# Level 0 of a wavelet convolution on half-array matmuls alone: half blocks of 64 pixels in two crossed phases

**Trace summary.** One profiled execution on the slowest core, in us unless ns is written; L12 is line 12 of the kernel. 1 busy time (PEld: TensorE's weight loads), 2 busy tenths in 40 slices (PEclk: granted clock), 3 DMA queues, 4 the chain that ended last, 5 costly groups with the idle time before them and its releaser, 6 DMA issues.

```text
span 1894.5 us, 92764 instructions
## 1 busy us (share of the span) xinstructions
PE 1786.4 (94%) x41696; PEld 1659.9 (88%) x41696; DVE 1485.2 (78%) x2790; ACT 1013.6 (54%) x1584; POOL 961.1 (51%) x966
## 2 busy tenths in 40 slices
PE   0898999999999999999999999999999999999997
PEld 0787888999989988988999999999999899999996
DVE  7777777788878877877888878888878788788864
ACT  7466675455545554545555555555555555555552
POOL 0254445464646454554545555554546465555545
PEclk9999999999999999999999999999999999999999
DMA  7677777767666766676676667767677667766643
GB/s 150 157 221 224 221 214 205 210 182 206 194 190 191 207 173 198 188 211 177 184 203 192 200 194 196 204 189 203 195 204 197 201 196 201 196 196 198 197 126 111
DMA packets 149080, 364.77 MB, mean 193 GB/s; under 512 B 24800, under 2 KB 61664, under 8 KB 148000
## 3 DMA queue, kind: packets, MB, share of 16 engines
q1 hardware_dynamic: 148688, 358.86, 67.1%
HBM read 194.56 MB, written 164.20 MB: 189 GB/s over the span
## 4 chain that ended last, share of the span: by engine, by line
POOL 38%; issue 37%; PE 22%; DMA 1%; DVE 1%; SPq 0%; DVEq 0%; POOLq 0%; ACT 0%
POOL X L352 30%; PE O L729 13%; POOL N L343 8%; PE A L729 4%; PE S L722 3%; PE S L742 1%; DMA table<-XHL 1%; PE S L754 0%; DVE XHL L544 0%; DMA TW<-table 0%; DMA out<-X 0%; DVE X L696 0%; POOL XHL L360 0%; DMA XN<-in_base_scale 0%; DVE XN L522 0%
## 5 line engine op out<-in xcount | busy, mean ns | idle before, releaser
L729 PE MATMUL O<-TW,XHL 128*128 128x192 f16 (+3 forms) x24192 | 1155.3, 217 | 24.6 <-issue 16.2
L729 PEld LDWEIGHTS O<-TW,XHL 64*128 64x128 f16 (+1 forms) x24192 | 1014.9, 96 | 102.5 <-issue 65.4
L352 POOL TENSOR_TENSOR X<-X,N 112x448 f32<-112x448 f32 x762 | 763.3, 1041 | 7.5
L343 POOL TENSOR_TENSOR N<-N 112x448 f32<-112x448 f32 x192 | 194.2, 1032 | 885.2 <-ACT N L436 885.2
L592 DVE TENSOR_TENSOR XHL<-S,XHL 128x448 f16<-128x448 f32 x672 | 395.0, 619 | 240.4 <-ACT XHL L399 239.9
L399 ACT ACTIVATE XHL<-S 128x448 f16<-128x448 f32 x672 | 335.0, 541 | 381.2 <-PE S L722 305.6
L615 DVE SCALAR_TENSOR_TENSOR X<-O,X 112x896 f32<-112x896 f32 (+2 forms) x480 | 481.7, 1004 | 71.3 <-PE O L729 67.7
L551 DVE BATCH_NORM_STATS2 ST<-X 112x6 f32<-112x448 f32 x768 | 440.4, 614 | 30.3 <-DMA X<-in_x 28.2
L729 PE MATMUL A<-TW,XH 64*128 64x80 f16 (+5 forms) x8256 | 399.7, 198 | 11.0 <-issue 11.0
L423 ACT ACTIVATE XN<-X,NB,RG 112x1024 f32<-112x1024 f32 (+1 forms) x288 | 386.9, 1376 | 1.3 <-DVE SQ L587 1.3
L729 PE MATMUL A<-TW,XL 64*128 64x96 f16 (+6 forms) x4128 | 368.8, 199 | 5.4 <-issue 5.2
(11 more groups left out here) (58 smaller groups left out, 330.9 us busy)
## 6 DMA issues: line engine op xcount, KB each, us to landing
X<-in_x SPq DMA_DIRECT2D x384, 392.0 KB
out<-X SPq DMA_DIRECT2D x384, 392.0 KB
TW<-table SPq DMA_DIRECT2D x384, 72.0 KB
TW<-table SPq DMA_DIRECT2D x384, 30.0 KB
table<-EC SPq DMA_DIRECT2D x6, 720.0 KB, 5.9
table<-EC SPq DMA_DIRECT2D x4, 600.0 KB, 5.5
table<-EC SPq DMA_DIRECT2D x2, 735.0 KB, 6.5
table<-X SPq DMA_DIRECT2D x1, 579.0 KB, 14.6
```

What stands on the lines that cost most here:

```text
L343: op = nc.gpsimd.tensor_tensor(v, v, n, ALU.add)
L352: op = nc.gpsimd.tensor_tensor(v, v, n, ALU.add)
L729: op = nc.tensor.matmul(bank, lhs, rhs, start=not begun[0], stop=True, skip_group_check=True)
```

**Timings so far.**

| what | before |
|---|---|
| median of 3 runs | 1913.69 us (1912.77 to 1921.07) |
| profiled execution, its own time | 1896.92 us |
| its span | 1894.5 us |
| TensorE matmul busy | 1786.4 us (94%) |
| VectorE busy | 1485.2 us (78%) |
| ScalarE busy | 1013.6 us (54%) |
| GpSimd busy | 961.1 us (51%) |
| 900 to 1100 us: TensorE / VectorE / ScalarE busy | 197.41 / 163.15 / 105.98 us of 200 |
| granted TensorE clock, mean | 0.992 of full speed |
| matmuls in level 0 (O<-TW,XHL) | 24192 |
| mean `final` on VectorE | 1004 ns |

**Task.**

```python
cur = gn(x)                            # mean and variance over 3 channels of an image
for i in range(3):
    co = haar2d(cur)                   # four bands of half the size
    cur = co[:, :, 0]
    coeffs[i] = dwconv5x5(co, wconv_w[i]) * wscale[i]
next_ll = 0
for i in reversed(range(3)):
    co = coeffs[i].at[:, :, 0].add(next_ll)
    next_ll = ihaar2d(co)
out = x + dwconv5x5(gn(x), base_w) * base_scale + base_b + next_ll
```

**Modification.** A block's 128 pixels are put in another order, so that the left 8 columns of the block lie on partitions 0 to 63 and the right 8 columns on 64 to 127. All of level 0 is then done with matmuls on half the array: `first` adds the left halves to bank 0 while the right halves are added to bank 1, `second` crosses them. In each phase a half block has three matmuls a product, one over the 8 rows of its own strip or its neighbour (128 columns) and two over 4 rows (64 columns). `own`, `outer` and `inner` go. A table entry is 16 columns wide and not 24, and level 0 has 16 entries instead of 32. ScalarE's normalising, which writes the new order, is two instructions (one per 8 rows) where it was one; the orders of work on TensorE, ScalarE and VectorE are rearranged. Cut to its core:

```diff
-    PX = PATCH * 2 * 24
+    PX0, PX = PATCH * 2 * 16, PATCH * 2 * 24
-        TW0 = sb("TW0", [128, 2, 16 * 48], f16)
+        TW0 = sb("TW0", [128, 2, 16 * 32], f16)
-                    src = bass.AP(table[0], ch * TABLE[0], [[PX, 32], [1, PX]])
-                    sp.dma_start(TW0[32 * r2:32 * r2 + 32, b, 2 * r2 * 48:2 * r2 * 48 + PX], src).then_inc(tw_in[b], 16)
+                    src = bass.AP(table[0], ch * TABLE[0], [[0, 2], [PX0, 16], [1, PX0]])
+                    sp.dma_start(TW0[r2:128:4, b, 2 * r2 * 32:2 * r2 * 32 + PX0], src).then_inc(tw_in[b], 16)
...
             def normalise(ch, n):
-                src = X[0:P, ch % SLOTS, :].rearrange("p (r j c) -> p j r c", r=R, c=16)[:, j0:j1, :, :]
-                dst = XN[0:P, j0 * 256:j1 * 256].rearrange("p (j r c) -> p j r c", r=R, c=16)
-                nc.scalar.activation(dst, src, ACT.Identity, scale=RG[0:P, 0:1], bias=NB[0:P, 0:1]).then_inc(norm_done, 1)
+                for row in range(2):
+                    src = X[0:P, ch % SLOTS, row * 8 * W:(row + 1) * 8 * W].rearrange("p (a b w) -> p a b w", b=2, w=W)
+                    dst = XN[0:P, row * 8 * W:(row + 1) * 8 * W].rearrange("p (w b a) -> p a b w", b=2, a=4)
+                    op = nc.scalar.activation(dst[:, :, :, 16 * j0:16 * j1], src[:, :, :, 16 * j0:16 * j1], ACT.Identity,
+                                              scale=RG[0:P, 0:1], bias=NB[0:P, 0:1])
+                op.then_inc(norm_done, 1)
...
                     high_1(ch, h)
                 if more:
                     normalise(ch + 1, 0)
+                    normalise(ch + 1, 1)
                 high_2(ch)
                 if more:
-                    normalise(ch + 1, 1)
                     normalise(ch + 1, 2)
...
+                final(ch, 0)
+                if stats:
+                    chan_stats(ch + 4, 4, 5)
                 for h in range(2):
                     low_1(ch, h)
-                final(ch, 0)
+                final(ch, 1)
+                final(ch, 2)
                 if stats:
-                    chan_stats(ch + 4, 4, 6)
+                    chan_stats(ch + 4, 5, 6)
                 low_2(ch)
...
+            LEFT, RIGHT = slice(0, 64), slice(64, 128)
+            def weights_0(ch, half, r0, r1, part, c0, c1):
+                return TW0[half, ch % 2, :].rearrange("p (r a c) -> p r a c", a=2, c=16)[:, r0:r1, part, c0:c1]
+            PIECES_0 = (((0, (0, 8), (4, 12), SHIFT), (1, (4, 8), (0, 4), SHIFT), (1, (0, 4), (12, 16), 0)),
+                        ((1, (0, 8), (4, 12), SHIFT), (0, (0, 4), (12, 16), SHIFT), (0, (4, 8), (0, 4), 2 * SHIFT)))
+            def half_products(ch, v, side, b, begun):
                 e0, e1 = REACH[v]
+                bank = bank_view(O[pair(ch, v)][b], 8, e1 - e0)
+                half = RIGHT if side else LEFT
                 for j in range(*BLOCKS[v]):
+                    c = 16 * j + 8 * side
+                    a0, a1 = max(c - 4, e0), min(c + 12, e1)
                     for part, wp in PRODUCTS:
+                        for row, (r0, r1), (w0, w1), shift in PIECES_0[b]:
+                            lhs = (XL if part else XH)[half, ch % 2, 4 * (j // 2) + 2 * row + j % 2, shift:shift + 128]
+                            yield add(bank[:, r0:r1, a0 - e0:a1 - e0], lhs,
+                                      weights_0(ch, half, w0, w1, wp, a0 - c + 4, a1 - c + 4), begun[b])
+            def first(ch, v, begun):
+                left, right = side_by_side(half_products(ch, v, 0, 0, begun), half_products(ch, v, 1, 1, begun))
+                left.then_inc(top_done, 1)
+                right.then_inc(bottom_done, 1)
+            def second(ch, v, begun):
+                wait(pe, top_done, at(6, ch, FIRSTS[v]))
+                wait(pe, bottom_done, at(6, ch, FIRSTS[v]))
+                return side_by_side(half_products(ch, v, 0, 1, begun), half_products(ch, v, 1, 0, begun))[1]
...
-                outer(ch, 0, begun[0])
+                first(ch, 0, begun[0])
                 if ch > 0:
                     outer_1(ch - 1)
-                inner(ch, 0, begun[0])
+                second(ch, 0, begun[0]).then_inc(o_done, 1)
+                wait(pe, fin, at(UNITS, ch, 0))
+                first(ch, 1, begun[1])
                 haar_1(ch)
-                own(ch, 0, begun[0]).then_inc(o_done, 1)
-                wait(pe, fin, at(UNITS, ch, 0))
-                own(ch, 1, begun[1])
+                wait(pe, fin, at(UNITS, ch, 1))
+                first(ch, 2, begun[2])
+                second(ch, 1, begun[1]).then_inc(o_done, 1)
+                second(ch, 2, begun[2]).then_inc(o_done, 1)
                 haar_2(ch)
...
+                wait(pe, fin, at(UNITS, ch, 2))
+                first(ch, 3, begun[3])
                 if more:
                     transposes(ch + 1, 0)
                     transposes(ch + 1, 1)
```

More of the change, by code:

```diff
@@ L34, in build @@
     EPS = 1e-5
-    PX = PATCH * 2 * 24
+    PX0, PX = PATCH * 2 * 16, PATCH * 2 * 24
     EDGE = 2 * 48
     FIRST, PIECES = 16, 4
-    STRIP = 8
-    STRIPS = 32 // STRIP
+    STRIPS = 4
     PXE = PX + EDGE
@@ L102, in build @@
         BWf, WSf, BSf, ZZf = carve(25), carve(LV * 4), carve(1), carve(LV * 4 * PATCH * PATCH)
-        EA = XHL[0:C, :, :, :, :].rearrange("p a b n m -> p (a b n m)")[:, 0:32 * PX]
+        EA = XHL[0:C, :, :, :, :].rearrange("p a b n m -> p (a b n m)")[:, 0:16 * PX0]
         EB = X[0:C, 3:6, :].rearrange("p s n -> p (s n)").bitcast(f16)[:, 0:32 * PXE + EDGE]
         PLACE = (EA, EB, EC)
-        ENTRY = (PX, PXE, PXE)
-        TABLE = (32 * PX, 32 * PXE + EDGE, 32 * PXE + EDGE)
+        ENTRIES = (16, 32, 32)
+        ENTRY = (PX0, PXE, PXE)
+        TABLE = (16 * PX0, 32 * PXE + EDGE, 32 * PXE + EDGE)
         table = [nc.dram_tensor(f"table{lv}", [C, TABLE[lv]], f16, kind="Internal") for lv in range(LV)]
@@ L183, in s_bank, with spread_places @@
             return S[S_OF[f"t{g}"]]
-        def spread_places(lv, tile, entries=range(32)):
-            for entry in entries:
-                rp, c = (entry // 16, entry % 16) if lv == 0 else (entry // 8 % 2, 8 * (entry // 16) + entry % 8)
+        def spread_places(lv, tile, entries=None):
+            for entry in entries or range(ENTRIES[lv]):
+                rp, c = (entry % 2, entry // 2) if lv == 0 else (entry // 8 % 2, 8 * (entry // 16) + entry % 8)
                 c2, q = c // 2, 2 * rp + c % 2
-                src = ZP[:, lv, PATCH * q:PATCH * q + PATCH, :, 14 - 2 * c2:38 - 2 * c2]
+                px, cols = (PX, 24) if lv else (PX0, 16)
+                src = ZP[:, lv, PATCH * q:PATCH * q + PATCH, :, 14 - 2 * c2:14 + cols - 2 * c2]
                 place = entry * ENTRY[lv] + (EDGE if lv else 0)
-                yield tile[:, place:place + PX].rearrange("p (n a b) -> p n a b", a=2, b=24), src
+                yield tile[:, place:place + px].rearrange("p (n a b) -> p n a b", a=2, b=cols), src
         def strip_leaving(ch):
@@ L207, in strip_spread, with strip_entries @@
             return (1 - n // STRIPS, n % STRIPS) if 0 <= n < 2 * STRIPS else None
-        def strip_entries(k):
-            return range(STRIP * k, STRIP * k + STRIP)
+        def strip_entries(lv, k):
+            n = ENTRIES[lv] // STRIPS
+            return range(n * k, n * k + n)
         @block.sync
@@ L292, in store_strip @@
                     sp.wait_ge(strip_ready, (1 - lv) * STRIPS + k + 1)
-                n0, n1 = STRIP * k * ENTRY[lv], STRIP * (k + 1) * ENTRY[lv]
+                entries = strip_entries(lv, k)
+                n0, n1 = entries[0] * ENTRY[lv], (entries[-1] + 1) * ENTRY[lv]
                 if lv > 0 and k == STRIPS - 1:
@@ L441, in root, with spread_strip @@
                 nc.scalar.activation(SQ[0:P, 1:2], SQ[0:P, 0:1], ACT.Sqrt).then_inc(root_done, 1)
-            def spread_strip(lv, k, n0, n1):
+            def spread_strip(lv, k, third):
                 for gone in range(k + 1) if lv == 0 else (k,):
                     act.wait_ge(strip_out[gone], (2 - lv) * 16)
-                for dst, src in spread_places(lv, EC, strip_entries(k)[n0:n1]):
+                entries = strip_entries(lv, k)
+                n0, n1 = (third * len(entries) + 2) // 3, ((third + 1) * len(entries) + 2) // 3
+                for dst, src in spread_places(lv, EC, entries[n0:n1]):
                     op = nc.scalar.activation(dst, src, ACT.Copy)
@@ L480, in _ @@
                 if strip is not None:
-                    spread_strip(*strip, 0, 3)
+                    spread_strip(*strip, 0)
                 n2_out(ch)
@@ L486, in _ @@
                 if strip is not None:
-                    spread_strip(*strip, 3, 6)
+                    spread_strip(*strip, 1)
                 if more:
@@ L490, in _ @@
                 if strip is not None:
-                    spread_strip(*strip, 6, STRIP).then_inc(strip_ready, 1)
+                    spread_strip(*strip, 2).then_inc(strip_ready, 1)
                 if ch % GC == 1 and not past_end(ch + 2):
```

(51 more changed lines are left out.)

**Forecast.** TensorE was taken as the bound, busy for 197.41 of 200 us. Level 0 was to save 80 us, about half given back (some 20 us issue stops, 20 to 35 us `low_2`), for 1868 us, range 1828 to 1930.

**After the run.** Slower: a run takes 25.6% more time than it did.

The changed kernel takes 2403.19 us (median of four runs, 2387.25 to 2413.64) and the kernel before 1913.23 us: a ratio of 1.256, with a 95% interval of 1.251 to 1.262. It is slower by a quarter; 1868 us was forecast. The profiled execution took 2401.78 us, with a span of 2400.0 us.

What follows compares the result with a forecast made beforehand.

Steps and rivals of the forecast that it cites:

- The pace of the short pairs: Level 0 on TensorE: a step of three half-array pairs costs 116 ns in place of 126, 0.85 us less a channel.
- The stops that are called issue: TensorE's stops of up to 2.4 us: if they grow with level 0's doubled instructions, some 20 us return.
- The way to the other side: Level 0's denser stream can't be issued at 30 ns a pair; at 43 ns about 2040 us, half that 1975; slower 0.20.
- 80 us less: Level 0 on TensorE: each channel 0.85 us shorter, 80 us over 96 channels.
- 40 to 55 us given back: About half the gain: some 20 us from issue stops and 20 to 35 us from TensorE waiting on `low_2`.
- VectorE and ScalarE: `low_2` behind two finals makes TensorE wait 20 to 35 us; ScalarE's two scattered-write instructions got no price, being 54% busy.

**Why the prediction was wrong.**

**The main cause.** The change doubles level 0's matmuls and weight loads, and TensorE then uses its instructions up faster than they are brought. They come in packets of 256, at the fastest about every 3.5 us (5% of the spacings in the changed kernel are under 3.47 us), some 73 per us; the new level 0 wants 102 per us. No second block is in store: at none of 513 block edges had the packet of the block after it landed. TensorE therefore stands for 454 us at the edges of such blocks, where it stood for 48. Shown twice over: with the two short matmuls of each phase put together, at the same columns though with other rows of the table, the stops in level 0 fell from 314 to 52 us and the kernel took 2132.29 us in place of 2403.19; with the kernel before cut into as many matmuls as the changed one and nothing else changed, these stops rose from 16 to 264 us and it took 2472.11 us in place of 1913.23, some 75 us of it array time that the cut itself adds.

The Trainium skill, "Runtime: NRT & Kernel Launch", section "Instruction fetch mechanics", says that instructions are refilled in blocks of 16 KiB, 256 instructions, and that the cost of crossing a block is mostly hidden. By the first the traces agree: 520 packets with 8.52 MB are 16.4 KB each, and the stops lie at the edges of blocks of 256. By the second they don't: 454 us weren't hidden, and the measurement decides.

**What bounds the kernel.** The prediction took TensorE for the bound. Right: it was busy for 197 of 200 us before. What was missed is that its array and its supply of instructions are two different limits.

**The pace of the short pairs.** A channel has 84 steps, each one whole-array matmul and a pair before (126 ns) and three half-array pairs now. The new step was estimated at 116 ns, from three 64-column pairs in a row (30 ns each) and 56 ns taken for a pair of 128 columns. Right: an unbroken stretch of 27 steps shows 118 ns, a gain of 8 ns x 84 x 96, about 64 us. Over the whole run, at the full clock and without gaps of over 300 ns, it is 120.5 ns for 126.7, 50 us. The gain is there, and it is lost in the stops.

**The stops that are called issue.** This is the step that failed. The prediction saw these stops, in which TensorE waits for nothing that the profile shows, and priced their growth at some 20 us, as if they rose in proportion to the number of instructions. On the level 0 matmuls alone they rose from 16 to 314 us. What counts is not the number but how fast a block of 256 is gone through: of the 211 blocks that took under 3 us 207 ended in a stop, of the 49 that took over 5 us only 8, and before no block took under 3 us. The numbers to see that were in the trace of before: its instruction packets came 3.86 us apart at the fastest (5%) and 5.20 in the median, and 43 of its 51 gaps already stood at a block's edge.

**The clock.** The prediction gave it no term. The granted clock fell to 1.2 GHz for 187 us of the run (32 before), and a pair then took 75 ns in place of 39. Behind the first 100 us each of the 46 falls had a stop of over 1 us shortly before it, though most of the 214 stops of that length were not followed by one. At twice the time for the same work, the 155 us more at the lower clock cost at most 78 us.

**The sum.** The prediction's own terms don't add up to its figure: 80 us less and 40 to 55 us given back make 1874 to 1889 us, not 1868. This slip is small beside the miss. The traces give 406 us more at the blocks' edges, 39 us more in other gaps of over 300 ns (61 against 22, mostly waits ahead of the transposes), at most 78 us by the clock, less 64 us by the shorter level 0, at most 459 us; the profiled executions differ by 505 us (2400.0 against 1894.5). The other 46 us or more lie in shorter waits: the gain of level 0 was 50 us and not 64, and the transposes and haar matmuls took 81 ns from start to start in place of 76, some 28 us. What makes these short waits was not traced.

**The way to the other side.** The prediction named what could make the kernel slower, a stream too dense to be issued for microseconds on end, but with the wrong mechanism (a slower pace of each short pair, 43 ns) and the wrong price, 2040 us for 2403. The pace holds; the stream breaks off.

**VectorE and ScalarE.** The prediction gave 20 to 35 us to `low_2`, the low part of level 2, as it now stands behind two finals. The transposes waited 2.0 us for it in the changed kernel, and 30 us for their own low parts, which wait for ScalarE. With the short matmuls merged they waited 49 us for `low_2`, but with the old normalising put back as well and the two finals still ahead, 2.2 us: the wait came with the normalising and not with the finals. ScalarE was passed over as only 54% busy. Its scattered writes take 1303 ns for 512 elements where 1024 in runs of 16 took 1236, so the normalising rose from 387 to 757 us. This cost nothing as long as TensorE starved: with the old normalising put back alone the kernel took 2398.18 us in place of 2403.19. With the short matmuls merged it cost 130 us (2132.29 us with the new normalising, 2001.86 with the old).

**What to carry to other kernels.**

Count TensorE's instructions per microsecond in each stretch, not only its columns: a half-array pair is four instructions, and a stretch that goes through 256 of them in under 3 us waited at nearly every block here (207 of 211). Before splitting matmuls to save columns, look at the idle time called issue on TensorE and at the spacing of the instruction queue's packets; if they already come close to the shortest spacing that is seen (here 3.5 us), fewer and wider matmuls are worth more than fewer columns. And an engine that is shown to cost nothing, as ScalarE here, was only shown so for the bound of that run.

**What the runs showed of the hardware.**

- In all six kernels (before, after and four variants) a stopped TensorE goes on 1.39 to 1.43 us (medians) after the instruction packet has landed, and in the five with half-array or cut matmuls 5% of the packets' spacings are under 3.47 to 3.54 us (shortest 3.21). In none of them had the packet of a later block landed when a block began. With the DMA engines at a share of 0.08 during one stop of 2.29 us, traffic isn't needed for it; whether less traffic would make the packets closer wasn't tried.
- With the short matmuls merged, two pairs of 128 columns took about as long as one of 128 and two of 64: 2 x 58 ns against 118 ns, both 256 columns, as long as the instructions are there.
- ScalarE's activation with floats written 8 elements apart: 2 x 1303 ns for 2 x 512 elements, against 1236 ns for 1024 elements in runs of 16, 2.1 times as long. Between the two shapes of each, one more element costs 1.83 ns (1771 - 1303 for 256) against 0.82 (1656 - 1236 for 512), so it isn't the second instruction alone; the order of reading changed with that of writing, and they weren't told apart. First the changed kernel, then the one before:

```profile
L431 ACT ACTIVATE XN<-X,NB,RG 112x512 f32<-112x512 f32 x384 | 438.0, 1303 | 1.3 <-DVE SQ L599 1.3
L431 ACT ACTIVATE XN<-X,NB,RG 112x768 f32<-112x768 f32 x192 | 319.3, 1771 | 0.0
```

```profile
L423 ACT ACTIVATE XN<-X,NB,RG 112x1024 f32<-112x1024 f32 x192 | 237.4, 1236 | 1.3 <-DVE SQ L587 1.3
L423 ACT ACTIVATE XN<-X,NB,RG 112x1536 f32<-112x1536 f32 x96 | 159.0, 1656 | 0.0
```

- A kernel whose TensorE work is cut finer can lose through the clock, too: 294 us at half rate in the kernel before with its matmuls cut, 32 us as it was, 31 us in the changed kernel with the short matmuls merged and the old normalising.
